# Three graph convolutions on one core: the bias moves from a one-row fp32 matmul to a VectorE addition

### What does this kernel compute?

```python
def _graph_conv(h, edge_fea, src, dst, inv_sqrt_deg, W, b, residual, act):
    m = h[src] + edge_fea
    agg = jax.ops.segment_sum(m, dst, num_segments=h.shape[0])
    rst = agg @ W + b
    rst = rst * inv_sqrt_deg
    if residual:
        rst = rst + h
    if act:
        rst = jax.nn.relu(rst)
    return rst
...
h = _graph_conv(h, edge_attr_128, src, dst, W0, b0, True, True)
h = _graph_conv(h, edge_attr_128, src, dst, W1, b1, True, True)
h = _graph_conv(h, edge_attr_128, src, dst, W2, b2, False, False)
return x + h
```

### What was edited?

The matmul with one row is removed in all three convolutions, and L1237 signals `p_done` itself. VectorE gets a new instruction ahead of L1185: it adds the broadcast bias to `p_ps` and writes a new SBUF tile of two buffers, `biased`. It increments a new semaphore, `biased_set`, and VectorE waits for that before L1185, which now reads `biased` in place of `p_ps`.

```diff
@@ conv: tiles and semaphores
             agg_t = sb("agg_t", [P, 2, P])
+            biased = sb("biased", [P, 2, P])
...
+            biased_set = sem("biased")
@@ VectorE, tile k-11
                             wait_for(v, out_stored[r // U], 16 * u)
-                        nc.vector.scalar_tensor_tensor(out=out_h[:, r, :], in0=p_ps[s][:, 0:P], scalar=self.isd_col[:, bass.ds(n, 1)],
+                        nc.vector.tensor_tensor(biased[:, s, :], p_ps[s][:, 0:P], bias[:, :], ALU.add).then_inc(biased_set, 1)
+                        wait_for(v, biased_set, n + 1)
+                        nc.vector.scalar_tensor_tensor(out=out_h[:, r, :], in0=biased[:, s, :], scalar=self.isd_col[:, bass.ds(n, 1)],
                                                        in1=res[:, r, :], op0=ALU.mult, op1=ALU.add).then_inc(out_set, 1)
@@ TensorE, tile k-10
-                        nc.tensor.matmul(p_ps[s][:, 0:P], agg_t[:, s, :], w[:, :], start=True, stop=False)
-                        nc.tensor.matmul(p_ps[s][:, 0:P], self.ones[0:1, :], self.gb_row[0:1, layer - 3, :],
-                                         start=False, stop=True).then_inc(p_done, 1)
+                        nc.tensor.matmul(p_ps[s][:, 0:P], agg_t[:, s, :], w[:, :], start=True, stop=True).then_inc(p_done, 1)
```

### What did one profiled run look like?

One profiled execution on the slowest core, in us unless ns is written; L12 is line 12 of the kernel. 1 busy time (PEld: TensorE's weight loads), 2 busy tenths in 40 slices (PEclk: granted clock), 3 DMA queues, 4 the chain that ended last, 5 costly groups with the idle time before them and its releaser, 6 DMA issues. The chain is left out here.

```text
span 3108.8 us, 61561 instructions
## 1 busy us (share of the span) xinstructions
PE 2673.3 (86%) x12167; PEld 2189.7 (70%) x12167; DVE 1792.1 (58%) x7124; ACT 1238.8 (40%) x4423; POOL 1961.0 (63%) x2086
## 2 busy tenths in 40 slices
PE   6777883088888879999997999998999998988887
PEld 5566673077677768878886888886888886877775
DVE  7787994066666658888885444444444443433332
ACT  6887994011111137777773222222222221111110
POOL 6766777677777767777774444443444444777777
PEclk9999997599999989999996555555555555555555
DMA  8999883034434334444443444443444443333332
GB/s 216 251 247 229 312 301 141 24 123 128 135 123 132 131 100 147 144 149 157 150 145 122 151 152 148 154 147 123 134 145 146 142 146 101 105 92 98 96 94 65
DMA packets 276284, 454.37 MB, mean 146 GB/s; under 512 B 54350, under 2 KB 138196, under 8 KB 276182
## 3 DMA queue, kind: packets, MB, share of 16 engines
q1 hardware_dynamic: 209872, 351.12, 35.9%
q0 software_dynamic: 62784, 100.54, 11.9%
q10 hardware_dynamic: 3526, 1.64, 0.2%
HBM read 249.71 MB, written 206.15 MB: 147 GB/s over the span
## 5 line engine op out<-in xcount | busy, mean ns | idle before, releaser
L1090 POOL DMA_INDIRECT c_src_h<-h_table,c_idx_now x588 | 568.4, 967 | 634.1 <-ACT c_idx_now L1199 575.3
L1002 PE MATMUL r_y_ps<-w,r_ht_masked 128*128 128x256 f32 x3136 | 756.8, 385 | 0.0
L1002 PEld LDWEIGHTS r_y_ps<-w,r_ht_masked 128*128 128x128 f32 x3136 | 576.4, 194 | 64.5
L1230 PE MATMUL c_a_ps<-c_same,c_src_h 128*128 128x128 f32 x1176 | 465.1, 499 | 80.3 <-DMA c_src_h<-h_table,c_idx_now 68.9
L1166 DVE SCALAR_TENSOR_TENSOR c_agg_t<-joins,c_agg_t,c_a_ps 128x128 f32<-128x128 f32 (+1 forms) x588 | 204.4, 348 | 524.9 <-PE c_p_ps L1238 524.4
L1238 PE MATMUL c_p_ps<-gb_row,ones 1*128 1x128 f32 x1176 | 465.7, 497 | 0.0
L1230 PEld LDWEIGHTS c_a_ps<-c_same,c_src_h 128*128 128x128 f32 x1176 | 294.5, 310 | 215.2 <-issue 167.2
L1238 PEld LDWEIGHTS c_p_ps<-gb_row,ones 1*128 1x128 f32 x1176 | 292.5, 308 | 132.0 <-issue 132.0
L1211 ACT ACTIVATE c_local_h<-c_local_h 128x128 f32<-128x128 f32 x392 | 121.8, 311 | 647.2 <-DVE c_local_h L1175 643.2
L1237 PE MATMUL c_p_ps<-gw,c_agg_t 128*128 128x128 f32 x1176 | 373.9, 422 | 0.0
L1231 PE MATMUL c_a_ps<-c_same,c_edge 128*128 128x128 f32 x1176 | 373.1, 421 | 0.0
(11 more groups left out here) (137 smaller groups left out, 4502.8 us busy)
## 6 DMA issues: line engine op xcount, KB each, us to landing
h_table<-h_ring SPq DMA_DIRECT2D x196, 256.0 KB
c_edge<-in_edge SPq DMA_DIRECT2D x84, 448.0 KB, 3.7
x_ring<-in_x SPq DMA_DIRECT2D x98, 256.0 KB
p_table<-p_out_ring SPq DMA_DIRECT2D x98, 256.0 KB
result<-res_ring SPq DMA_DIRECT2D x98, 256.0 KB
r_pair_bc<-pairs SPq DMA_DIRECT2D x56, 448.0 KB
c_res<-h_table SPq DMA_DIRECT2D x56, 448.0 KB, 3.9
h_table<-c_local_h SPq DMA_DIRECT2D x56, 448.0 KB, 4.3
```

Of the source, the lines that this page charges most:

```text
L1002: last = nc.tensor.matmul(y_ps[s][:, 0:2 * P], ht_masked[:, (j - Y) % 7, q, :], w[:, 2 * q:2 * q + 2, :].rearrange("c r o -> c (r o)"), st ...
L1090: pool.indirect_dma_start(src_h[:, j, :], None, source[:, :], bass.IndirectOffsetOnAxis(ap=idx_now[:, j, 0:1], axis=0)).then_inc(gathered[ ...
L1230: nc.tensor.matmul(a_ps[s][:, 0:P], src_h[:, r, :], same[:, s, :], start=True, stop=False)
```

### How fast was the old version?

| | us |
|---|---|
| time, median of 3 runs | 3107.58 (3100.37 to 3110.11) |
| span of the profiled execution | 3108.8 |
| TensorE busy | 2673.3 (86%) |
| GpSimd busy | 1961.0 (63%) |
| VectorE busy | 1792.1 (58%) |
| ScalarE busy | 1238.8 (40%) |

### Did it help?

Change in run time: -11.6%.

| | before | after |
|---|---|---|
| median of the runs, us | 3106.53 (3100.37 to 3110.11, 4 runs) | 2745.71 (2744.09 to 2747.60, 4 runs) |
| span of the profiled execution, us | 3108.8 | 2743.9 |
| mean granted TensorE clock | 0.735 | 0.863 |

The ratio is 0.8839, with a 95% interval of 0.8827 to 0.8852: 11.6% less time. The forecast was 2747 us, in a range of 2700 to 2820.

The account below looks back on a forecast made before the run. Convolutions 3 and 4 were taken as bound by TensorE, convolution 5 by GpSimd's queue. 2 x 196 tiles x (2.30 - 1.38) = 361 us saved; 3108.8 - 361 - 1.2 = 2747 us, range 2700 to 2820.

Parts of the forecast that it names:

- TensorE's tile: Convolutions 3 and 4: without the one-row matmul, three full matmuls take 1.28 us a tile instead of 2.30, at half clock.
- rival C: TensorE: the stall before L1230's weight load stays, giving 1.57 us a tile and 2821 us; chance 0.06.
- F: TensorE's clock rises in convolutions 3 and 4, its tile 0.64 us, with no other time; expected 6 in 10.
- The wait on itself: VectorE: L1185 starts 0.40 us after the addition; the 0.03 for the wait came from a setup instruction, L319 after L317.
- VectorE's tile: VectorE's instructions per tile grow from 0.92 to 1.32 us with the addition and its wait, above TensorE's 1.28.
- The ring between VectorE and TensorE: L1166 needs an earlier L1237, which needs an earlier L1185; 0.3 us to spare, so VectorE need not wait.
- The store's loop: The store of local_h must land before L1175 rewrites that half five tiles later: 5.8 us needed, so 1.35 us a tile.
- The 1.38: Time of a tile in us taken for convolutions 3 and 4, from VectorE's 1.32, the store's 1.35 and the loop's turn.
- Rival A: Tile at the floor of GpSimd and TensorE, 1.26 to 1.30 us: 2700 to 2716 us; chance 0.13.
- B: The store of local_h holds VectorE every seventh tile: 1.50 us a tile, 2794 us; chance 0.17.
- D: SBUF ports: each GpSimd DMA is held for one L1185, 0.35 us; convolution 5 loses 136 us; 2973 us; chance 0.04.
- E: Slower than before: port holds in convolution 5, twice per GpSimd instruction, 0.69 us, give 3241 us; chance 0.02.

Follow-up runs that it names:

- e2: Kernel before, with the one-row bias matmul gone and nothing in its place, so no bias in the projection: 2705.16 us, ratio 0.8694.
- e11: Kernel before, with a full-array bias matmul for the first 28 tiles of each convolution, one-row after: 2878.59 us profiled, 2709.84 in the other execution.
- e3: Kernel after, with the addition moved ahead of L1168, so two instructions stand between it and its reader: 2711.55 us, ratio 0.8712.
- e7: Kernel after, plus one VectorE addition per tile of two SBUF operands that nothing waits for: 2823.65 us, ratio 0.9069.
- e1: Kernel before, with the one-row bias matmul replaced by a full-array one (identity times broadcast bias), VectorE unchanged: 2706.69 us, ratio 0.8697.
- e4: Kernel before, with the change made in convolution 5 alone: 3110.36 us, ratio 0.9999.
- e10: e1 plus a spare VectorE addition per tile with one operand in PSUM and one in SBUF: 2702.30 us, ratio 0.8696.
- e5: Kernel before, with the one-row bias matmul cut to 8 of its 128 columns: 2856.36 us, one execution.
- e6: Kernel before, with the one-row bias matmul replaced by one of 64 rows, so half the edges get no bias: 2765.75 us, one execution.
- e8: Kernel after, with VectorE's loop of the convolutions unrolled to 28 tiles per turn instead of 14: 2777.33 us, ratio 0.8922.

### Why was the prediction right, point by point?

**TensorE's tile.** Predicted 2.30 to 1.28 us at half clock. e2 has 1.28 at a clock of 0.53, in a stretch of 3 us, so the stalls did belong to the change of form, and rival C (the stall stays) is out. But the price of the one-row matmul, 1.02 us, was read as its price, and it is its price at half clock: at full clock, in convolution 3 of e11, the tile with it is 1.28, next to nothing beyond the 1.26 of GpSimd. The step "convolutions 3 and 4 are bound by TensorE" names the engine and misses that the clock was part of the reason. By these two traces either one alone, full forms only or a full clock, opens the way to 1.28. The kernel after has both.

**The clock** (F, 6 in 10). It rose, and TensorE was busy for 160 of 200 us with 142 tiles, 1.13 us each. As the prediction said, that gave no time: VectorE sets the tile, and TensorE waits for it.

**The wait on itself.** Predicted 0.40 us from the addition to L1185, as 0.28 + 0.03 for the wait + 0.09 for the address; measured 0.41 to 0.42 in the loop. The written-out steps, which work out no address, have 0.32: so 0.04 and 0.10. Both parts were right, and the setup row was the right neighbour for the wait. The bounds were 0.31 to 0.51. (That the difference is the address is argued from the two kinds of code; no run takes the address alone away.)

**VectorE's tile.** Predicted 1.32, measured 1.35: the slots are 0.20, 0.26, 0.21, 0.41 and 0.27. e3 and e7 show from both sides that this queue is the bound: less wait, less time; one more slot of 0.20, 78 us more.

**The other loops.** The ring between VectorE and TensorE has room, as said: VectorE was idle for 1.7 us in 142 tiles ahead of L1168. The store's loop was put at P = 1.35 and counted as level with VectorE's. It is not: L1177 waited 0.0 us after. That step failed in size, as the loop needs less than 1.35; it shows at 1.26 (16.1 us of wait in e2, 17.5 in e1), and there in VectorE's spare time. The 1.38 rested in part on it. What stands in its place is the loop's turn: 1.35, and 0.58 us each 14 tiles, is 1.39, less the written-out steps at 1.24. Over the whole of both convolutions it is (272.7 + 265.6) / 390 = 1.38 us. So the VectorE side of the sum was right to 0.03 us. That the total came within 2 us is luck: the 0.06 that the forecast put on its 1.32 rested on a loop that didn't bind and on a turn that it hadn't sized, and the 4 us by which the two convolutions saved less than 361 are covered by the 6.4 us ahead of them, where the change touches nothing.

**Convolution 5.** Counted at nothing, under GpSimd's 2.60: it is (e4).

**Rival A,** the floor of GpSimd at 1.26, was not reached by the change, but by e1, e2, e3 and e10, at 2702 to 2712 us, where A had 2700 to 2716. **B** (the store) didn't come. **D and E** (ports): the gather went from 957 to 987 ns, 0.03 us and not 0.35. By the Trainium skill (SBUF — State Buffer, "Who interferes with whom") a VectorE instruction with two SBUF inputs contends with a GpSimd instruction that reads SBUF, over a shared pair of ports that is an exclusive lock. The trace shows no hold of that size: L1189 has two SBUF inputs in every tile after, and the gather is 0.03 us longer; in e7, with one such instruction more, it has 964 ns. When in its time a gather reads SBUF, no row shows. In convolution 5 the gather has 984 ns after and 988 before, so that there it is not the addition that makes it long; what does is open. (In D's sum 392 x 0.35 is 137, not 136, which changes nothing.)

### What carries over to other kernels?

A TensorE that is busy for all of the time at half its clock has two possible faults, the instruction and the clock, and its row of "100 of 100" doesn't tell them apart: ask what a tile costs at either level before the gain is put down to an instruction that goes. Before work moves to another engine, work out that engine's new tile with its wait on itself: here 0.20 us of slot and 0.21 us of wait, and the way that kept the work on TensorE, in the form of its neighbours (e1), gave 39 us more (44 by the ratios). Where the wait can't be avoided, put other instructions between producer and reader (e3, 34 to 39 us).

### What was not expected of the hardware?

- The clock's level depends on what came before. With the same instructions the tile is 1.28 us at 1.00 or 2.30 at 0.50 (e11), and each holds for hundreds of us. It fell right behind a wait of TensorE (1.29 us in e5, 1.54 in e11, 1.47 in e2). How it came back differs with what TensorE then ran, busy throughout: three full matmuls, after 3 us (e2); a fourth of 64 rows, after 54 and 66 us (e6); a fourth of one row and 8 columns, within 8 us at the start of convolutions 3 and 4, once after 55 us within the loop, and once not in 320 (e5); a fourth of one row and 128 columns, never, in the kernel before for some 450 us in each of convolutions 3 and 4, and in e11 for 380. A TensorE that isn't full needn't lose the clock: after the change it is busy for 160 of 200 us, in short pauses, and the clock stays at 1.00. Why one row keeps it down isn't settled.
- A partial form costs a stall on either side at both levels: 0.77 and 0.72 us between loads at half clock, 0.41 and 0.43 at full (e6), where full forms stand 0.43 and 0.22 apart. With 64 rows at half clock it is the same 0.72 and 0.77 as with one.
- A longer loop body isn't free: five holes of 5 us in convolution 4 with 28 tiles in VectorE's loop (e8), none with 14.
